# The first self-attention of a Perceiver: scores in sixteen array tiles, sums by columns of ones

### What does this kernel compute?

```python
def _L0_attn_ref(x, Wq, bq, Wk, bk):        # x: layer-normed (128, 32, 128); 16 heads of 8
    B, N, C = x.shape; H = 16; Dh = 8
    q = (x @ Wq + bq).reshape(B, N, H, Dh).transpose(0, 2, 1, 3)
    k = (x @ Wk + bk).reshape(B, N, H, Dh).transpose(0, 2, 1, 3)
    v = k
    attn = softmax(einsum('bhnd,bhmd->bhnm', q, k) * C ** -0.5, axis=-1)
    out = einsum('bhnm,bhmd->bhnd', attn, v)
    return out.transpose(0, 2, 1, 3).reshape(B, N, C)
...
x = x + _L0_attn_ref(_layernorm(x), L0_attn_Wq, L0_attn_bq, L0_attn_Wk, L0_attn_bk)
```

### What does the change do?

Queries and keys are split by groups of four heads (32 rows each). One score matmul takes 32 rows of one group and one sequence, K = 32, 32 columns, 128 moving columns; sixteen of them fill the sixteen 32x32 tiles of the array, and the keys are masked four ways and not sixteen. The masked keys, transposed, serve as the values. Four columns of a 0/1 mask beside the values give the sums of the exponentials in the attention matmul; the division comes after it, on 128x128. The scale moves from the mask to the queries. Scores take four banks of PSUM in place of two buffers of one, the block of the normalisation shares banks with the stage, and the projections run two tiles ahead. The diff without declarations of semaphores and of unchanged tiles:

```diff
@@ -1105,38 +1105,34 @@
 
 
 def phase_attn0(nc, sh, wq, bq, wk, bk):
     SCALE = D ** -0.5
+    GW = SQ + 4
     with ExitStack() as ctx:
         sb, psum, sem = memory(nc, ctx)
...
+        qbias = sb("b_qbias", [D, 1])
...
-        KR = sb("b_KR", [D, 2, BPT, 4, SQ])
-        KP = sb("b_KP", [D, 2, BPT, H, SQ])
-        VB = sb("b_VB", [P, 2, BPT, D])
-        DS = sb("b_DS", [P, 2, H, SQ])
-        ES = sb("b_ES", [P, 2, H, SQ])
-        EN = sb("b_EN", [P, 2, H, SQ])
+        KS = sb("b_KS", [D, 2, BPT, SQ])
+        KP = sb("b_KP", [D, 2, BPT, 4, SQ])
+        VB = sb("b_VB", [P, 2, BPT, HG, GW])
+        DS = sb("b_DS", [P, 2, HG, 4, SQ])
+        ES = sb("b_ES", [P, 2, HG, 4, SQ])
...
+        mx = sb("b_mx", [P, 2, H])
+        rden = sb("b_rden", [P, HG, 4])
+        ON = sb("b_ON", [P, HG, 4, HD0])
+        head4 = sb("b_head4", [D, 4])
...
+        b_s = psum("b_bs", (P, HG, 512))
         b_qk, b_v, b_o, b_t = psum("b_bqk"), psum("b_bv"), psum("b_bo"), psum("b_bt")
-        b_s = [psum("b_bs0"), psum("b_bs1")]
...
@@ -1144,12 +1140,11 @@
...
-        phase_norm(nc, sh, "b_n_", loads)
+        phase_norm(nc, sh, "b_n_", loads, [b_o, b_t])
         block = ctx.enter_context(nc.Block())
 
         def run(eng, step):
-            step(Step(-1, 1, NT))
-            for g in range(4):
+            for g in range(-2, 4):
                 step(Step(g, g % 2, NT))
             with eng.Fori(2, NT // 2 - 1) as j:
                 for r in range(2):
@@ -1157,55 +1152,50 @@
             for g in range(NT - 2, NT + 1):
                 step(Step(g, g % 2, NT))
 
-        def masked_keys(eng, par, b):
-            return eng.tensor_tensor(KP[:, par, b:b + 2, :, :], bcast(KR[:, par, b:b + 2, 0, :], 2, H),
-                                     bcast(bcast(head16[:, :], 1, 2), 3, SQ), ALU.mult)
         @block.tensor
         def _(pe):
             pe.wait_ge(w_in, 64)
 
             def step(s):
                 g, par = s.g, s.r
-                if s.on(-1):
+                if s.on(0):
                     wait(pe, q_ev, g + 1)
-                    wait(pe, k_ev, g + 1)
-                    rhs = sh.XNT[:, ds(P * (g + 1), P)]
-                    nc.tensor.matmul(b_qk[:, 0:P], wq_s[:, :], rhs, start=True, stop=True)
-                    nc.tensor.matmul(b_qk[:, P:2 * P], wk_s[:, :], rhs, start=True, stop=True).then_inc(qk_ps, 1)
-                if s.on(0):
                     wait(pe, kp_ok, g + 1)
-                    wait(pe, kv_ok, g + 1)
-                    wait(pe, d_ok, g - 1)
+                    wait(pe, d_ok, g)
+                    pe.sem_inc(taken, 1)
                     for b in range(BPT):
-                        last = nc.tensor.matmul(b_s[par][b * SQ:(b + 1) * SQ, :], Q[:, par, b * SQ:(b + 1) * SQ],
-                                                KP[:, par, b, :, :], start=True, stop=True, tile_position=(0, b * SQ))
+                        for hg in range(HG):
+                            rows = slice(32 * hg, 32 * hg + 32)
+                            last = nc.tensor.matmul(b_s[b * SQ:(b + 1) * SQ, hg, 0:P],
+                                                    Q[rows, par, b * SQ:(b + 1) * SQ], KP[rows, par, b, :, :],
+                                                    start=True, stop=True, tile_position=(32 * hg, b * SQ))
                     last.then_inc(s_ps, 1)
                 if s.on(1):
-                    wait(pe, n_ok, g)
+                    wait(pe, e_ok, g)
                     wait(pe, t_ev, g - 1)
                     for hg in range(HG):
-                        last = nc.tensor.transpose(b_t[:, hg * P:(hg + 1) * P], EN[:, 1 - par, 4 * hg:4 * hg + 4, :],
+                        last = nc.tensor.transpose(b_t[:, hg * P:(hg + 1) * P], ES[:, 1 - par, hg, :, :],
                                                    sh.ident[:, :])
                     last.then_inc(t_ps, 1)
-                if s.on(-1):
+                if s.on(-2):
+                    wait(pe, q_ev, g + 2)
                     wait(pe, k_ev, g + 2)
-                    wait(pe, v_ok, g + 1)
+                    rhs = sh.XNT[:, ds(P * (g + 2), P)]
+                    nc.tensor.matmul(b_qk[:, P:2 * P], wk_s[:, :], rhs, start=True, stop=True)
+                    nc.tensor.matmul(b_qk[:, 0:P], wq_s[:, :], rhs, start=True, stop=True).then_inc(qk_ps, 1)
+                if s.on(0):
+                    wait(pe, v_ok, g)
                     for b in range(BPT):
-                        last = nc.tensor.matmul(b_v[:, b * D:(b + 1) * D], KR[:, 1 - par, b, :, :], sh.ident[:, :],
-                                                start=True, stop=True)
+                        last = nc.tensor.transpose(b_v[:, b * D:(b + 1) * D], KP[:, par, b, :, :], sh.ident[:, :])
                     last.then_inc(v_ps, 1)
                 if s.on(1):
                     wait(pe, t_ev, g)
                     wait(pe, v_ok, g)
-                    wait(pe, x_ok, g - 1)
+                    wait(pe, n_ok, g - 1)
                     for b in range(BPT):
                         for hg in range(HG):
-                            last = nc.tensor.matmul(b_o[b * SQ:(b + 1) * SQ, hg * SQ:(hg + 1) * SQ],
-                                                    ET[:, 1 - par, hg, b * SQ:(b + 1) * SQ],
-                                                    VB[:, 1 - par, b, hg * SQ:(hg + 1) * SQ],
+                            last = nc.tensor.matmul(b_o[b * SQ:(b + 1) * SQ, hg * GW:(hg + 1) * GW],
+                                                    ET[:, 1 - par, hg, b * SQ:(b + 1) * SQ], VB[:, 1 - par, b, hg, :],
                                                     start=True, stop=True, tile_position=(0, b * SQ))
                     last.then_inc(o_ps, 1)
 
@@ -1214,88 +1204,88 @@
         @block.scalar
         def _(act):
             act.wait_ge(w_in, 64)
+            act.wait_ge(bias_ok, 1)
+            act.wait_ge(ones_ok, 8)
             nc.scalar.activation(warm[:, :], bias[:, 0:1], ACT.Exp)
 
             def step(s):
                 g, par = s.g, s.r
-                if s.on(-1):
-                    wait(act, qk_ps, g + 2)
-                    wait(act, s_ps, g)
-                    wait(act, v_ps, g)
-                    wait(act, kp_ok, g)
-                    wait(act, kv_ok, g)
-                    nc.scalar.activation(KR[:, 1 - par, :, :, :],
-                                         bcast(b_qk[:, P:2 * P].rearrange("p (b q) -> p b q", b=BPT), 2, 4),
-                                         ACT.Identity, bias=bias[:, 1:2]).then_inc(k_ev, 1)
-                    nc.scalar.activation(Q[:, 1 - par, :], b_qk[:, 0:P], ACT.Identity, bias=bias[:, 0:1]).then_inc(q_ev, 1)
                 if s.on(1):
                     wait(act, t_ps, g)
                     wait(act, o_ps, g - 2)
                     nc.scalar.activation(ET[:, 1 - par, :, :].rearrange("p a b -> p (a b)"), b_t[:, :], ACT.Copy
                                          ).then_inc(t_ev, 1)
+                if s.on(-2):
+                    wait(act, qk_ps, g + 3)
+                    wait(act, kp_ok, g + 1)
+                    nc.scalar.activation(KS[:, par, :, :].rearrange("p b k -> p (b k)"), b_qk[:, P:2 * P],
+                                         ACT.Identity, bias=bias[:, 1:2]).then_inc(k_ev, 1)
+                    wait(act, s_ps, g + 1)
+                    nc.scalar.activation(Q[:, par, :], b_qk[:, 0:P], ACT.Identity, bias=qbias[:, :], scale=SCALE
+                                         ).then_inc(q_ev, 1)
+                if s.on(0):
+                    wait(act, v_ps, g + 1)
+                    wait(act, o_ps, g - 1)
+                    nc.scalar.activation(VB[:, par, :, :, 0:SQ].rearrange("p b g d -> p (b g) d"),
+                                         b_v[:, :].rearrange("p (c d) -> p c d", d=SQ), ACT.Copy).then_inc(v_ok, 1)
                 if s.on(0):
                     wait(act, d_ok, g + 1)
-                    wait(act, n_ok, g - 1)
-                    wait(act, z_ok, g - 1)
-                    nc.scalar.activation(ES[:, par, :, :], DS[:, par, :, :], ACT.Exp).then_inc(e_ok, 1)
+                    wait(act, t_ps, g - 1)
+                    nc.scalar.activation(ES[:, par, :, :, :], DS[:, par, :, :, :], ACT.Exp).then_inc(e_ok, 1)
 
             run(act, step)
 
         @block.gpsimd
         def _(pool):
-            nc.gpsimd.tensor_scalar(head16[:, :], sh.sixteenth[:, :], SCALE, None, ALU.mult).then_inc(h16_ok, 1)
-            pool.wait_ge(h16_ok, 1)
+            for par in range(2):
+                for b in range(BPT):
+                    nc.gpsimd.tensor_copy(VB[:, par, b, :, SQ:GW], bcast(sh.quarter[:, :], 1, HG)).then_inc(ones_ok, 1)
+            pool.wait_ge(head_ok, 1)
 
             def step(s):
                 g, par = s.g, s.r
-                if s.on(-1):
-                    wait(pool, k_ev, g + 2)
-                    wait(pool, s_ps, g)
-                    masked_keys(nc.gpsimd, 1 - par, 0).then_inc(kp_ok, 1)
```

(75 more changed lines are left out.)

### What did one profiled run look like?

How to read it: one execution, slowest core, us unless ns; L and a number is a source line. 1 busy time by engine, 2 the same in 40 slices (tenths; PEclk the granted TensorE clock), 3 DMA queues, 4 the chain that set the end, 5 groups by cost and what they waited for, 6 DMA issues and landing times. The chain is left out here.

```text
span 2893.4 us, 70443 instructions
## 1 busy us (share of the span) xinstructions
PE 2370.2 (82%) x20920; PEld 1837.1 (63%) x20959; DVE 1764.7 (61%) x5309; ACT 1546.4 (53%) x3802; POOL 654.1 (23%) x1127
## 2 busy tenths in 40 slices
PE   5999999967649997999999999998256105479997
PEld 3777777745436666999999999997115103334444
DVE  5788788769844444656665666665798987521000
ACT  5888888844322224555555555554379638542221
POOL 2445454447513220111111111111000030000000
PEclk9999999989969997999999999998597655589999
DMA  3222222200000002111101011010000000010001
GB/s 89 74 75 71 73 74 74 60 3 0 19 5 0 0 0 59 32 29 29 30 27 30 27 30 30 28 27 23 13 0 0 0 0 4 0 41 0 0 0 29
DMA packets 150473, 79.92 MB, mean 28 GB/s; under 512 B 33504, under 2 KB 148592, under 8 KB 150128
## 3 DMA queue, kind: packets, MB, share of 16 engines
q1 hardware_dynamic: 150384, 78.77, 9.6%
HBM read 58.80 MB, written 19.92 MB: 27 GB/s over the span
## 5 line engine op out<-in xcount | busy, mean ns | idle before, releaser
L914 POOL TENSOR_TENSOR c_ON<-c_O,c_rden 128x512 f32<-128x512 f32 x128 | 133.4, 1042 | 718.4 <-DVE c_O L1091 718.4
L1077 DVE CUSTOM_DVE_ANT_0 c_SM<-c_bs,c_MB 128x257 f32<-128x257 f32 x512 | 215.1, 424 | 97.8 <-PE c_bs L941 95.9
L1036 ACT ACTIVATE c_OT<-c_bt 128x512 f32<-128x512 f32 x128 | 76.5, 597 | 367.2 <-PE c_bt L979 367.2
L952 PE MATMUL c_bo<-c_C,c_PT 128*128 128x128 f32 x2048 | 270.0, 275 | 0.3 <-ACT c_PT L1043 0.3
L941 PE MATMUL c_bs<-c_cT,c_QP 128*128 128x257 f32 x1024 | 266.5, 383 | 0.6 <-DVE c_cT L1059 0.5
L952 PEld LDWEIGHTS c_bo<-c_C,c_PT 128*128 128x128 f32 x2048 | 258.6, 192 | 7.3 <-ACT c_PT L1043 0.5
L666 ACT ACTIVATE a_PR<-a_SM,a_nmx 128x257 f32<-128x257 f32 x512 | 253.4, 499 | 4.0 <-issue 3.6
L1029 ACT ACTIVATE c_PR<-c_SM,c_nmx 128x257 f32<-128x257 f32 x512 | 253.6, 505 | 0.0
L713 DVE CUSTOM_DVE_ANT_0 a_SM<-a_bs,a_MB 128x257 f32<-128x257 f32 x512 | 188.0, 423 | 44.4 <-PE a_bs L534 38.5
L941 PEld LDWEIGHTS c_bs<-c_cT,c_QP 128*128 128x128 f32 x1024 | 175.9, 192 | 15.4 <-DVE c_cT L1059 0.9
L1099 DVE COPY c_PT<-c_bp 128x512 f32<-128x512 f32 x128 | 88.6, 692 | 132.8 <-PE c_bp L989 132.8
(11 more groups left out here) (479 smaller groups left out, 5722.0 us busy)
## 6 DMA issues: line engine op xcount, KB each, us to landing
a_C<-in_ctx_dram SPq DMA_DIRECT2D x128, 128.0 KB, 2.1
ctxT_dram<-a_cT SPq DMA_DIRECT2D x128, 128.0 KB, 1.9
c_C<-in_ctx_dram SPq DMA_DIRECT2D x128, 128.0 KB, 2.1
c_CL<-in_ctx_dram SPq DMA_DIRECT2D x128, 64.0 KB, 2.9
a_MK<-in_mask_Bx1xSxS_bk_dram SPq DMA_DIRECT2D x128, 32.1 KB, 1.9
X<-in_x_dram SPq DMA_DIRECT2D x4, 512.0 KB, 6.2
g_h<-in_L_ffn_h_w_dram SPq DMA_DIRECT2D x2, 1024.0 KB, 7.9
out_dram<-X SPq DMA_DIRECT2D x1, 2048.0 KB, 8.7
```

The costliest lines, as they stand in the source:

```text
L914: nc.gpsimd.tensor_tensor(ON[:, par, :, :], O1[:, :, :], bcast(rden[:, par, :], 2, D), ALU.mult).then_inc(on_ok, 1)
L952: last = nc.tensor.matmul(b_o[:, hg * D:(hg + 1) * D], PT[:, pair, i, c, :], C[:, (s.r - 2) % 8, c, :], start=(c == 0), stop=(c == 1))
L1077: nc.vector.tensor_tensor_reduce(SM[:, par, hg, :], b_s[hg % 2][:, 0:SK], MB[:, :], 1.0, NEG1, ALU.add, ALU.max, mx[:, par, hg:hg + 1]).th ...
```

### What were the times without the change?

| | |
|---|---|
| median of three runs | 2889.09 us |
| profiled execution | 2895.22 us, its span 2893.4 us |
| busy over the span | TensorE 82%, VectorE 61%, ScalarE 53%, GpSimd 23% |
| stage of the change, 614.6 to 780.5 us | 165.90 us |
| busy there | TensorE 124.25 us, VectorE 147.56, ScalarE 64.94, GpSimd 117.81 |
| granted TensorE clock there | 0.99 of full speed |

### Did it help?

New time over old: 0.9752, so faster.

The kernel after the change takes 2818.25 us (median of four runs, 2815.66 to 2822.2) against 2889.54 us (four runs, 2885.73 to 2896.13): a ratio of 0.9752, 95% interval 0.973 to 0.9775, 71 us faster. The forecast was 2841 us with a range of 2826 to 2862: the direction holds, the gain was half as large again as forecast, and the time lies under the range. The profiled execution has a span of 2818.6 us.

What follows compares the result with a forecast made beforehand. VectorE was taken to bound the first self-attention stage before, TensorE after: its terms made 3.5 to 3.75 us a tile, put at 3.75. 32 x (5.35 − 3.75) = 51 us, less 3 for lead-in, gave 2841 us, range 2826 to 2862.

Steps and rivals of the forecast that it cites:

- VectorE set the period: First self-attention stage: VectorE, busy 147.56 of 165.90 us, sets the 5.35 us a tile and falls from 4.8 to about 2.2.
- the normalisation as gone: First self-attention stage: GpSimd's normalisation between exponential and transpose disappears; no size given.
- TensorE sets the period after the change: First self-attention stage: TensorE becomes the limit at 3.5 to 3.75 us a tile, put at 3.75 with some waiting.
- maximum and subtraction end well before the next scores: First self-attention stage: one score buffer in place of two was expected to cause no trouble; no size given.
- The price of the scores: TensorE's 16 small score matmuls, 32 records like the attention matmuls' 0.90 us, put at 0.9 to 1.1 us.
- The other terms: TensorE's other work a tile: transposes 0.49 us, values as transposes 0.49, attention matmuls 1.01, projections 0.64.
- The longer lead-in: Start of the first self-attention stage: some 3 us taken off the 51 us gain.
- The way to a slower kernel that the prediction named: Score matmuls: array tiles don't run side by side, 3.4 us, period 6.0, kernel 2910 us; chance of slower 0.07.

### Why was the prediction right in its direction and too small in its size?

The change made the self-attention stage shorter from 5.35 to 3.10 us a tile; 32 tiles at 2.25 us less are 72 us, and the kernel went from 2889.54 to 2818.25 us (ratio 0.9752). The main cause is that VectorE, which set the period before, lost its masking of keys and values and its sums. With copies of these three operations put back into the changed kernel, 2.63 us a tile, it took 2892.69 us, a ratio of 1.0001 to the kernel before: no other part of the change is worth anything while VectorE carries that load. Taking the load away was needed, then, but most of it alone brought only a third of the gain.

**VectorE set the period: right, but there was a second limit close behind.** The forecast let TensorE take over at once. With VectorE's key masks and value masks left out of the old kernel (its sums stayed), the period fell from 5.35 to 4.69 us only and the kernel gained 24 us: the transposes waited 0.6 us a tile for GpSimd, which normalised the exponentials ahead of them. GpSimd in turn waited 1.8 us a tile for VectorE's reciprocals, and VectorE's sum 1.4 us a tile for the attention matmuls of the tile before, so that this limit was a chain through three engines and not the load of one. With the normalisation left out as well, the period was 3.99 us, TensorE was busy 121.95 of 123.40 us, and the gain was 50 us. The remaining 22 us of the 71 come with the rest of the change; since TensorE was full at that point, they need its shorter work, whose share no run measured alone. The prediction named the normalisation as gone, without a price; since the change takes it away anyway, no error came from that.

**TensorE sets the period after the change: right, nearly.** It is busy 92% of the stage. But the forecast had maximum and subtraction end well before the next scores, with one score buffer in place of two. They don't: in every other step the scores wait 0.37 us for VectorE's subtraction, which makes 0.15 us a tile. With the attention matmuls in another order TensorE's work fell by 0.45 us a tile and the period only by 0.14; the kernel took 2816.21 us, which can't be told from the change. The stage is close to two limits at once.

**The price of the scores: this step failed.** The prediction put the 16 score matmuls, 32 records, at the 0.90 us that the 32 records of the attention matmuls had taken, or somewhat more, as if a record had a fixed price of 28 ns. They take 0.51 us, 0.46 from start to start, 16 ns a record, although each moves 128 columns where an attention record moves 36. What the attention matmuls paid for wasn't their number but their order: four in a row used the same 32 columns of the array. With the sequence innermost, so that neighbours use different array tiles, the same attention matmuls took 0.47 us and not 0.92. The order of the score matmuls doesn't matter (2820.68 us when turned, ratio 0.9747), since in either order the next one uses another tile. The Trainium skill, page "TensorE: Matmul & The Clock Gate", section "The mechanism", states that a weight load overlaps matmuls in flight only where it goes to other rows of the array. Here each of the turned attention matmuls uses all 128 rows, and still their 32 weight loads of 0.11 us lie within 0.35 us, beside matmuls in flight, so the measurement decides against that as the condition.

**The other terms.** Values as transposes were put at 0.49 us and take 0.53, the attention matmuls at 1.01 and take 1.02, the transposes 0.49 as before. The projections were left at 0.64 us and take 0.45, which I didn't foresee; in the old kernel they stood between attention matmuls and scores, now between two sets of transposes, but no run tried that alone, and the cause stays open. The sum of the forecast was 3.53 to 3.73 us, put at 3.75 with waiting; measured are 2.95 plus 0.15 of waiting, 3.10. Against the upper end of the sum, the scores took 0.64 us less (0.46 for 1.1) and the projections 0.19 less, values and attention matmuls 0.05 more, and the waiting is 0.15 where 0.02 was left for it: 0.65 us a tile, 21 us in 32 tiles. The longer lead-in, put at 3 us, is hardly there: the first exponential starts at 614.7 us and started at 614.0. Together these are the 23 us between 2841 and 2818.

**The way to a slower kernel that the prediction named did not occur.** By its estimate, sixteen array tiles one after another would have taken 3.4 us a tile of rows; the 0.51 us show that they run side by side.

**The projections two tiles ahead are a small part.** With one tile of lead in the changed kernel the scores waited some 0.5 us a tile for the masked keys, the period was 3.32 us, and the kernel took 2822.73 us (ratio 0.9761, within the interval of the change).

### What carries over to other kernels?

Ask for the limit behind the limit: freeing the engine that sets the period pays down to the next chain only, and here the gain came in three steps (24, 50 and 71 us), each limit uncovered by the one before. Don't price small matmuls by a fixed cost per record taken from others; look whether neighbours in the order use the same array tile, because turning two loops halved the same work, 0.92 to 0.47 us (the kernel's time hardly moved, since another wait lay close behind). Softmax sums as extra columns of the second matmul, with the division after it on a quarter of the elements, took a reduction and a wait out of the loop for a multiply of 0.29 us; no run tried that part alone.

### What did the runs show of the hardware that I had not expected?

- Sixteen small float32 matmuls, two records each, took 0.47 and 0.51 us when neighbours used different array tiles, 15 to 16 ns a record, and 0.92 us, 29 ns a record, when four in a row shared a tile. Without the 0.20 us of the last record, the attention matmuls' 32 starts lie within 0.27 us in the first order and within 0.72 us in the second, 9 and 23 ns from start to start. The Trainium skill, page "TensorE: Matmul & The Clock Gate", section "Wait — 56ns, not 53.3ns?", gives about 25 ns as the least from start to start; the matmuls that share a tile come near that, and those in different tiles lie well below it.
- VectorE and GpSimd slow each other. GpSimd's masked keys of 128x1024 took 2864 ns in the old kernel, where VectorE masked keys during part of that time, and 1910 ns once VectorE's masking of keys and values was left out. So part of the 24 us that this gained may have come by way of GpSimd; since GpSimd waited 49.3 us in the old stage for VectorE's reciprocals, it did not set the period there. With copies of VectorE's former operations put into the changed kernel, VectorE's addition of 128x128 to X took 605 ns on average and 292 in the change: in every other step it ran beside GpSimd's masking, 0.86 us, and in the others alone, 0.29 us. GpSimd's group with VectorE's part left out:

```profile
L1162 POOL TENSOR_TENSOR b_KP<-b_KR,b_head 128x1024 f32<-128x1024 f32 x30 | 57.3, 1910 | 0.0
```
